# Decoder layer on eight cores: a low-rank term moved into the last down product, and the last norm split between two engines

### What is the reference?

```python
x = _layernorm(x + attn(x))                       # autocorrelation, top 6 lags
x = _layernorm(x + xattn(x, ctx, Wq, Wk, Wv, Wo))  # 16 heads, 4 kv heads
def _qlora_linear(x, wq, A, B):
    w = jnp.tile(wq, (1, 4))
    return x @ w.T + (x @ A.T @ B.T) * 0.5         # rank 2
def ffn(x):                                        # hidden 1376 = 4 quarters of 344
    gate = silu(_qlora_linear(x, w1q, a1, b1))
    up = _qlora_linear(x, w3q, a3, b3)
    return _qlora_linear(gate * up, w2q, a2, b2)
x = _layernorm(x + ffn(x))
```

### What was edited?

1. `b2` no longer goes to every partition by DMA; it becomes two rows (96 and 97) of the third chunk of `W2`. The two totals per row stand in columns 96 and 97 of the tile `TL`, which TensorE turns once and VectorE copies into rows 96 and 97 of the third chunk of `HFT`. The third chunk's two matmuls, with 98 rows, come last, behind the four of the other chunks and that turn. VectorE adds the down product to `XN2` itself.
2. VectorE adds the first two gated quarters (`H01`), so TensorE turns three tiles and not four. The first VectorE sum covers two quarters and comes ahead of `hidden(3)`.
3. Gate and up have a semaphore each, and each gate is finished ahead of its up.
4. The right half of the last norm is done by ScalarE: subtract the mean, then scale.
5. The three products on GpSimd have a buffer each, so the third does not wait for ScalarE's sum of the first.

```diff
-            def low_rank(q):
-                for w, b in ((0, g_b[q]), (1, u_b[q])):
-                    ins = pe.matmul(b[:, 0:FQ], TS[0:3 * LG, :], BS[0:3 * LG, w, q, :], start=False, stop=True)
-                ins.then_inc(gu_ps, 1)
+            def low_rank(q, w):
+                b, done = ((g_b, gate_ps), (u_b, up_ps))[w]
+                pe.matmul(b[q][:, 0:FQ], TS[0:3 * LG, :], BS[0:3 * LG, w, q, :], start=False, stop=True).then_inc(done, 1)
...
-            gate_up(2, (0,))
             pe.wait_ge(bs_spread, 6 * 16)
             pe.wait_ge(ts_lo, 1)
-            low_rank(0)
-            low_rank(1)
-            gate_up(2, (1,))
-            low_rank(2)
-            gate_up(3)
-            low_rank(3)
+            for q in range(2):
+                low_rank(q, 0)
+            for q in range(2):
+                low_rank(q, 1)
+            for q in (2, 3):
+                for w in range(2):
+                    gate_up(q, (w,))
+                    low_rank(q, w)
...
+            def down(n, c):
+                rows = FW[c] if c < FC - 1 else LOW_ROW + R
+                return pe.matmul(down_b[n][:, 0:HALF], HFT[0:rows, c, :], W2[0:rows, c, n * HALF:(n + 1) * HALF],
+                                 start=c == 0, stop=c == FC - 1)
+
             pe.wait_ge(silu_done, 2)
-            for q in range(4):
+            pe.wait_ge(h_folded, 1)
+            turn_hidden(H01, True, False)
+            for q in (2, 3):
                 pe.wait_ge(h_done, q + 1)
-                turn_hidden(Hb[:, q, :], q == 0, q == 3)
+                turn_hidden(Hb[:, q, :], False, q == 3)
             pe.wait_ge(loaded["w2"], 16)
             for n in range(2):
-                for c in range(FC):
+                for c in range(FC - 1):
                     if n == 0:
                         pe.wait_ge(hft_out, c + 1)
-                    ins = pe.matmul(down_b[n][:, 0:HALF], HFT[0:FW[c], c, :], W2[0:FW[c], c, n * HALF:(n + 1) * HALF],
-                                    start=c == 0, stop=c == FC - 1)
-                ins.then_inc(down_ps, 1)
+                    down(n, c)
+
+            pe.wait_ge(silu_done, 4)
+            pe.wait_ge(low_total, 1)
+            pe.transpose(tl_b[0:LOW_ROW + R, 0:ROWS], TL[:], EYE[:]).then_inc(tl_ps, 1)
+            pe.wait_ge(hft_out, FC)
+            pe.wait_ge(low_rows, 1)
+            for n in range(2):
+                down(n, FC - 1).then_inc(down_ps, 1)
...
             for q in range(4):
-                act.wait_ge(gu_ps, q + 1)
+                act.wait_ge(gate_ps, q + 1)
                 act.activation(SG[:, q, :], g_b[q][:, 0:FQ], ACT.Silu, scale=RSTD[:, 1, :]).then_inc(silu_done, 1)
...
             root(2)
-            act.wait_ge(normed, 3)
+
+            act.wait_ge(mean_negated, 1)
+            act.activation(ROWSB[:, HALF:D], ROWSB[:, HALF:D], ACT.Identity, bias=nm3[:]).then_inc(last_centred, 1)
+            act.wait_ge(last_centred, 1)
+            act.wait_ge(rstd_done, 4)
+            act.activation(ROWSB[:, HALF:D], ROWSB[:, HALF:D], ACT.Identity, scale=RSTD[:, 2, :]).then_inc(last_scaled, 1)
+            act.wait_ge(last_scaled, 1)
             act.dma_start(out[:, HALF:D], ROWSB[:, HALF:D]).then_inc(stored, 16)
...
-                if q >= 2:
-                    pool.wait_ge(low_summed, q - 1)
-                pool.tensor_tensor(PA[:, q % 2, :], Hb[:, q, :], A2[:, 1, q, :], ALU.mult).then_inc(low_prods, 1)
+                pool.tensor_tensor(PA[q], Hb[:, q, :], A2[:, 1, q, :], ALU.mult).then_inc(low_prods, 1)
...
+            dve.memset(TL[:], 0.0).then_inc(low_cleared, 1)
+            dve.memset(HFT[S:LOW_ROW, FC - 1, :], 0.0).then_inc(low_cleared, 1)
+            dve.memset(t2[:], 0.0).then_inc(low_cleared, 1)
...
-            for q in range(3):
-                hidden(q)
-
-            low_rank_sum(0, 0, 0)
+            hidden(0)
+            hidden(1)
+            dve.wait_ge(h_done, 2)
+            dve.tensor_tensor(H01, Hb[:, 0, :], Hb[:, 1, :], ALU.add).then_inc(h_folded, 1)
+            hidden(2)
+            low_rank_sum(0, 0, 0, 2)
             hidden(3)
-            low_rank_sum(1, 0, 1, 2)
-            low_rank_sum(2, 0, 3)
-            low_rank_sum(3, 1, 3)
+            dve.wait_ge(h_done, 4)
+            low_rank_sum(1, 0, 2, 2)
+            low_rank_sum(2, 1, 3, 1)
             settle()
-            link(dve.tensor_reduce(ts2[:, 0:1], t2[:, 0, 0:3], AX.X, ALU.add))
+            dve.wait_ge(low_summed, 3)
+            dve.tensor_reduce(TL[:, LOW_ROW:LOW_ROW + R], t2[:], AX.X, ALU.add).then_inc(low_total, 1)
+            dve.wait_ge(tl_ps, 1)
+            dve.tensor_copy(HFT[LOW_ROW:LOW_ROW + R, FC - 1, :], tl_b[LOW_ROW:LOW_ROW + R, 0:ROWS]).then_inc(low_rows, 1)
             dve.wait_ge(x2n_done, 1)
-            mark(dve.scalar_tensor_tensor(out=RES[:, 0, :], in0=B2[:, 0, :], scalar=ts2[:, 0:1], in1=XN2[:], op0=ALU.mult, op1=ALU.add))
-            dve.wait_ge(low_summed, 3)
-            link(dve.tensor_reduce(ts2[:, 1:2], t2[:, 1, :], AX.X, ALU.add))
-            cols = [slice(n * HALF, (n + 1) * HALF) for n in range(2)]
-            for c in cols:
-                dve.scalar_tensor_tensor(out=RES[:, 1, c], in0=B2[:, 1, c], scalar=ts2[:, 1:2], in1=RES[:, 0, c],
-                                         op0=ALU.mult, op1=ALU.add).then_inc(res_done, 1)
-            for n, c in enumerate(cols):
-                dve.wait_ge(res_done, n + 1)
+            for n in range(2):
+                c = slice(n * HALF, (n + 1) * HALF)
                 dve.wait_ge(down_ps, n + 1)
-                dve.tensor_tensor(ROWSB[:, c], down_b[n][:, 0:HALF], RES[:, 1, c], ALU.add).then_inc(rows_added, 1)
+                dve.tensor_tensor(ROWSB[:, c], down_b[n][:, 0:HALF], XN2[:, c], ALU.add).then_inc(rows_added, 1)
                 dve.wait_ge(rows_added, n + 1)
                 measure(2, n)
             aggregate(2)
+            dve.tensor_scalar(nm3[:], mv[:, 2, 0:1], -1.0, None, ALU.mult).then_inc(mean_negated, 1)
             rstd(2)
             norm_half(2, 0)
-            norm_half(2, 1)
```

More of the change, by code:

```diff
@@ L30 @@
 R = 2
+LOW_ROW = 96
 LG = 32
@@ L62, in dft_tables, with decoder_layer @@
     return fwd.astype(np.float32), inv.astype(np.float32), corr.astype(np.float32)
-def decoder_layer(nc, xT, xN, ctxT, wkT, wvT, wqT, woT, w13, w2T, a13, b13, a2, b2, fwd, inv, ctab, eye, out):
+def decoder_layer(nc, xT, xN, ctxT, wkT, wvT, wqT, woT, w13, w2T, a13, b13, a2, fwd, inv, ctab, eye, out):
     ctx = ExitStack()
@@ L99, in decoder_layer @@
         W2 = sb("W2", [FC, D])
-        A13, B13, B2 = sb("A13", [KD, 3 * LG]), sb("B13", [BW]), sb("B2", [R, D])
+        A13, B13 = sb("A13", [KD, 3 * LG]), sb("B13", [BW])
         B13H, B13L = sb("B13H", [BW], F32R), sb("B13L", [BW], F32R)
@@ L125, in decoder_layer @@
         SG, Hb, HFT = sb("SG", [4, FQ]), sb("Hb", [4, FQ]), sb("HFT", [FC, ROWS])
[L126 to L131, removed]
+        t2, TL = sb("t2", [R, 4]), sb("TL", [LOW_ROW + R])
+        PA = [PP[:].rearrange("p a b r -> p (a b r)")[:, q * FQ:(q + 1) * FQ] for q in range(2)] + [PR[:].rearrange("p a b r -> p (a b r)")[:, 0:FQ]]
+        H01 = XS[:].rearrange("p a b r -> p (a b r)")[:, 0:FQ]
+        nm3 = sb("nm3", [1])
+        UNUSED = [E1, WM, WF, VB[:].rearrange("p b f -> p (b f)"), QC[:].rearrange("p a b g s -> p (a b g s)"), CORR]
         bk = [bank(f"bank{i}") for i in range(8)]
@@ L138, in decoder_layer @@
             bk[3], bk[6], bk[6], [bk[0], bk[1], bk[2], bk[5]], [bk[7], bk[4], bk[6], bk[3]], [bk[7], bk[0], bk[1]], [bk[4], bk[6]])
+        tl_b = bk[5]
         names = ["xT", "xN", "ctx", "fwd0", "fwd1", "inv", "ctab", "eye", "wk", "wv"]
-        names += [f"wq{v}" for v in range(KV)] + [f"wo{v}" for v in range(KV)] + ["a13", "b13", "w13", "w2", "a2", "b2"]
+        names += [f"wq{v}" for v in range(KV)] + [f"wo{v}" for v in range(KV)] + ["a13", "b13", "w13", "w2", "a2"]
         loaded = {n: sem("in_" + n) for n in names}
@@ L164, in decoder_layer @@
         m4_ready = sem("m4_ready")
-        res_done, rows_added = sem("res_done"), sem("rows_added")
-        gu_ps, silu_done, h_done, hf_ps, hft_out, down_ps = (
-            sem("gu_ps"), sem("silu_done"), sem("h_done"), sem("hf_ps"), sem("hft_out"), sem("down_ps"))
+        rows_added, h_folded, low_cleared, low_total, tl_ps, low_rows = (
+            sem("rows_added"), sem("h_folded"), sem("low_cleared"), sem("low_total"), sem("tl_ps"), sem("low_rows"))
+        mean_negated, last_centred, last_scaled = sem("mean_negated"), sem("last_centred"), sem("last_scaled")
+        gate_ps, up_ps, silu_done, h_done, hf_ps, hft_out, down_ps = (
+            sem("gate_ps"), sem("up_ps"), sem("silu_done"), sem("h_done"), sem("hf_ps"), sem("hft_out"), sem("down_ps"))
         dch, ach, busy_set, eps_set = sem("dve_chain"), sem("act_chain"), sem("busy_set"), sem("eps_set")
@@ L204, in _ @@
             load("a2", A2[:], a2.unsqueeze(0).to_broadcast([P, R, 4, FQ]))
-            load("b2", B2[:], b2.unsqueeze(0).to_broadcast([P, R, D]))
```

(24 more changed lines are left out.)

### What does the profiler show before the change?

How to read it: one execution, slowest core, us unless ns; L and a number is a source line. 1 busy time by engine, 2 the same in 40 slices (tenths; PEclk the granted TensorE clock), 3 DMA queues, 4 the chain that set the end, 5 groups by cost and what they waited for, 6 DMA issues and landing times.

```text
span 78.0 us, 1496 instructions; the slowest of 8 cores (76.0 to 78.0 us)
## 1 busy us (share of the span) xinstructions
PE 67.9 (87%) x548; PEld 56.1 (72%) x548; DVE 42.2 (54%) x112; ACT 48.2 (62%) x121; POOL 32.2 (41%) x21
## 2 busy tenths in 40 slices
PE   3993499999999999999989999999999999999100
PEld 1372446799759999998969978787764999987000
DVE  1030079767870891345263756684217845899970
ACT  6142068591799709979997799993003597678010
POOL 6700000011007980592972954999960001970000
PEclk9999999999999999999999999999999999999995
DMA  0778999999999999962999955676100000000003
GB/s 4 261 98 212 309 326 305 300 330 349 306 337 322 356 344 329 363 246 72 279 333 292 283 168 158 172 199 194 38 0 0 0 0 0 0 0 0 0 0 135
DMA packets 4146, 14.46 MB, mean 185 GB/s; under 512 B 940, under 2 KB 1836, under 8 KB 3884
## 3 DMA queue, kind: packets, MB, share of 16 engines
q1 hardware_dynamic: 3996, 14.25, 58.9%
q10 hardware_dynamic: 144, 0.13, 0.5%
HBM read 14.05 MB, written 0.26 MB: 184 GB/s over the span
## 4 chain that ended last, share of the span: by engine, by line
PE 64%; DVE 12%; DMA 9%; ACT 8%; issue 3%; SPq 2%; DVEq 0%
PE bank L239 14%; PE bank L362 11%; DMA CT<-in_ctab 9%; PE bank L454 5%; PE bank L262 4%; PE bank L335 4%; PE bank L268 4%; PE bank L246 3%; PE bank L223 2%; PE bank L308 2%; PE bank L357 2%; PE bank L344 2%; ACT bank L607 2%; ACT WOH L589 2%; PE bank L230 2%
## 5 line engine op out<-in xcount | busy, mean ns | idle before, releaser
L690 POOL TENSOR_TENSOR WOL<-WO,WOH 128x1536 fp32r<-128x1536 f32 x4 | 13.9, 3464 | 8.5 <-ACT WOH L589 8.5
L262 PE MATMUL bank<-BUSY 128*128 128x512 bf16 x29 | 8.1, 435 | 1.2 <-DVE BUSY L746 1.2
L239 PE MATMUL bank<-XT,WQ 128*128 128x128 f32 x72 | 8.5, 275 | 0.0
L239 PEld LDWEIGHTS bank<-XT,WQ 128*128 128x128 f32 x72 | 8.3, 192 | 0.0
L512 ACT ACT_TABLE_LOAD x6 | 7.7, 1283 | 0.8 <-PEq L996 0.7
L702 POOL TENSOR_TENSOR PA<-Hb,A 128x344 f32<-128x344 f32 x3 | 3.7, 1230 | 8.2 <-DVE Hb L917 8.2
L262 PEld LDWEIGHTS bank<-BUSY 128*128 128x128 bf16 x29 | 3.0, 110 | 5.1 <-issue 1.9
L694 POOL TENSOR_TENSOR W13L<-W,WKVR 128x688 fp32r<-128x688 f32 (+1 forms) x2 | 6.3, 3158 | 0.1
L589 ACT ACTIVATE WOH<-WO 128x1536 fp32r<-128x1536 f32 x4 | 5.9, 1486 | 0.1
L670 POOL CAST B13H<-B 128x43 fp32r<-128x43 f32 x1 | 0.3, 336 | 13.6 <-DMA B<-in_b 13.6
L607 ACT ACTIVATE bank<-bank,nb 128x128 f32<-128x128 f32 x16 | 5.4, 341 | 0.6 <-DVE nb L823 0.5
(11 more groups left out here) (175 smaller groups left out, 173.9 us busy)
## 6 DMA issues: line engine op xcount, KB each, us to landing
WQ<-in_wqT SPq DMA_DIRECT2D x4, 768.0 KB, 15.2
WO<-in_woT SPq DMA_DIRECT2D x4, 768.0 KB, 22.3
W<-in_w SPq DMA_DIRECT2D x1, 1376.0 KB, 7.1
A<-in_a SPq DMA_DIRECT2D x1, 1376.0 KB, 17.6
WKV<-in_wkT SPq DMA_DIRECT2D x1, 768.0 KB, 9.3
WKV<-in_wvT SPq DMA_DIRECT2D x1, 768.0 KB, 11.2
W<-in_w2T SPq DMA_DIRECT2D x1, 768.0 KB, 9.9
IT<-in_inv SPq DMA_DIRECT2D x1, 512.0 KB, 9.8
```

What stands on the lines that cost most here:

```text
L239: ins = pe.matmul(dst[:, m * P:(m + 1) * P], wts[:, k, m * P:(m + 1) * P], act[:, k, :], start=i == 0, stop=i == KD - 1)
L262: pe.matmul(dst[:], BUSY[:, 0:P], BUSY[:], start=True, stop=True)
L690: pool.tensor_tensor(WOL[:, v], WO[:, v], WOH[:, v].bitcast(F32), ALU.subtract).then_inc(wo_lo, 1)
```

### What were the times without the change?

| what | value |
|---|---|
| time, median of 3 runs | 79.75 us (79.56 to 79.94) |
| the profiled execution's own time | 79.74 us |
| span of its slowest core (core 7) | 78.0 us |
| spans of the 8 cores | 76.0 to 78.0 us |
| busy in the span: PE, DVE, ACT, POOL | 67.9, 42.2, 48.2, 32.2 us |
| chain that ended last, by engine | PE 64%, DVE 12%, DMA 9%, ACT 8% |

### Did it help?

Run time went up by 1.0%.

The changed kernel took 80.5 us (median of 6 runs; the kernel before 79.59 us in the same comparison), a ratio of 1.0101 with an interval of 1.006 to 1.0142: about 0.8 us slower (by the interval 0.5 to 1.1 us). Ratios compare fast runs alone (one of the changed kernel's six, at 81.4 us, was slow), and the profile of the kernel with four turns, further down, is of a slow run, in which core 1 lost its time ahead of the middle norm.

A forecast was written before the change was run, and what follows sets the result against it. The prediction took VectorE's chain to end the last stage before the change, with a new round trip then behind TensorE's stream. First addition +0.2 us and last norm -0.25 us gave about nothing: 79.7 us, range 79.1 to 80.3.

The forecast's parts named there:

- What ends the stage before: Last stage, kernel before: VectorE's chain ends last, adding only at 72.29 us; TensorE's first half is done near 70.9 us.
- The first down matmul stays at 69.5 us: Last stage: the last gated quarter, and with it the first down matmul, comes no sooner than before, at about 69.5 us.
- The trip, from the first down matmul to the first addition: 3.0 us: Last stage: four matmuls at 0.47 us each, turn 0.25 us, copy with hand-overs 0.35 us, last matmul 0.5 us.
- The first addition 0.2 us later: Last stage, the addition that opens the last norm: at 72.5 us, 0.2 us later than before.
- The last norm 0.25 us shorter: From the statistics' merge to the issue of the right half's store: 1.55 us in place of 1.78 us.
- The strongest way to the other side: Last gated quarter 0.6 us later, VectorE's added operations held up beside GpSimd's products: 80.3 us; slower overall had chance 0.24.

The follow-up runs named there:

- the kernel with four turns: The changed kernel without VectorE's addition of two quarters, so that TensorE turns four quarters; ratio to the kernel before 1.0075 (1.0036 to 1.0113).

### Why was the prediction wrong?

The forecast was no change (79.7 us, 79.1 to 80.3, 0.43 for a time within 0.5%); the kernel became 1.0% slower, 80.5 us.

The main cause is the new round trip of the low-rank totals from VectorE through TensorE and back, ahead of the last two down matmuls. Put alone into the kernel before, it made it 0.8% slower (ratio 1.008, 1.0044 to 1.0115), and the right half's store was issued 0.60 us later, counted from the middle norm's merge of statistics, as all times below that name no other start. Undone alone in the changed kernel, with all the other parts kept (VectorE multiplies by b2 again), the time was that of the kernel before (0.9987, 0.9956 to 1.0018) and the first addition came 1.03 us sooner.

Why the trip costs: before, VectorE multiplied the totals by b2 while TensorE made the down product, and was the slower of the two. Its last 1.7 us (from the reduction of the sums to the first addition) were replaced by a wait for TensorE's four matmuls, the turn, the copy of two rows and the last matmul, 2.29 us with the trip put alone into the kernel before. In the changed kernel VectorE, relieved of its work, stands idle for 1.1 and 0.9 us in there.

Three steps of the forecast failed: it left the first down matmul where it was, and that came 0.50 us late; it priced the trip 0.33 us too low; and it counted 0.25 us for a shorter last norm, of which nothing reached the end. Together that is 1.08 us. The forecast's own sum was 0.05 us less than before, and the span ended 1.03 us later.

Point by point:

- **What ends the stage before.** The forecast read that VectorE's chain ends last and that the left half's down product waits. That was right: with b2 back on VectorE the down product started 0.47 us later than before, and the first addition stayed where it was (10.72 against 10.71 us).
- **The first down matmul stays at 69.5 us.** This step failed. It came at 8.42 us in place of 7.92 us, 0.50 us late. The forecast saw that the low-rank sum now stands ahead of the last gated quarter, but set the earlier gates and the saved turns against it in full, and gave the new addition of two quarters on VectorE no term. The addition took 0.96 us, and the sum 1.09 us where 0.86 us was forecast; both ran beside GpSimd's products. The last quarter started 0.93 us late (6.79 against 5.86 us); 0.50 us of that reached the down product. Not all of it did, as in the kernel before TensorE's twelve turns ran without a gap for 2.82 us from 66.66 us on: the nine turns of the first three quarters, 0.235 us each, ended by this estimate near 68.8 us, and the last quarter was ready at 68.01 us. Moving the last quarter ahead of the sum gave 0.61 us back, though it made the quarter 1.51 us sooner; leaving out the addition, with one more quarter to turn, gave 0.35 us.
- **The trip, from the first down matmul to the first addition: 3.0 us.** The mechanism was right, the size was not: 3.33 us. The four matmuls took 1.80 us (forecast 1.9), the turn and the copy up to the next matmul 72.41 - 71.65 = 0.76 us (forecast 0.6; of it 0.31 us up to the copy, put at 0.25, and 0.45 us from the copy on, put at 0.35, for which no row was given), the last matmul up to the addition 73.18 - 72.41 = 0.77 us (forecast 0.5). The forecast priced the last matmul by the spacing in a running stream, 0.47 us; here TensorE starts the matmul from idle and VectorE waits for it, so that its whole length and the hand-over show.
- **The first addition 0.2 us later.** It came 11.75 - 10.71 = 1.04 us later: 0.50 us from the late start of the stream, and 0.54 us from the trip (3.33 us where before took 2.79 us from the first down matmul to the addition).
- **The last norm 0.25 us shorter.** This step failed too. With the right half on ScalarE its store was issued 1.62 us behind the last merge of statistics in place of 1.79 us, 0.17 us sooner; ScalarE's pass over 256 columns took 0.51 us where 0.4 us was estimated from 0.71 us for 512, as half the columns do not take half the time. But the forecast counted to the issue of the store and not to its landing, and the store that was issued sooner took longer to land. In the view of the DMA issues the last figure is the time from issue to landing in us, in before and then in after:

```profile
out_rows<-ROWSB ACTq DMA_DIRECT2D x1, 128.0 KB, 1.8
...
out_rows<-ROWSB ACTq DMA_DIRECT2D x1, 128.0 KB, 2.0
```

  Counted from the last merge, the right half landed at 3.60 us in before and at 3.59 us in after, and the span ended at 4.00 and 3.98 us (medians of the eight cores). The left half's store is issued at 1.46 us in both kernels, and the right half lands 0.33 us behind the left in both. That the right half's data waited for the left's would fit this; no run separates the two stores, so the reason stays open.
- **The strongest way to the other side.** It was named: the last quarter comes 0.6 us late because VectorE's added operations are held up beside GpSimd's products, which was to give 80.3 us. It happened, with 0.93 us at the quarter and 0.50 us at the first down matmul; the time went beyond 80.3 us because the trip and the last norm fell short as well. It was given as a risk, though the trace of the kernel before holds a sign of it: two of its low-rank sums have one shape and read two tiles of SBUF, and in this timeline of before the first takes 0.55 us and the second 1.24 us:

```profile
65.92 3.67 POOL L702 TENSOR_TENSOR PA<-Hb,A 128x344 f32<-128x344 f32 x3 [8.16 <-DVE Hb L917]
...
66.67 0.55 DVE L912 SCALAR_TENSOR_TENSOR X1T<-Hb,A 128x344 f32<-128x344 f32 x1
...
68.72 1.24 DVE L912 SCALAR_TENSOR_TENSOR CORR<-Hb,A 128x344 f32<-128x344 f32 x1
```

Both lie under GpSimd's three products, which run from 65.92 to 69.59 us without a gap; the second sum, last in line there, ends only after the last product has (69.96 us). A third sum of that shape, behind the products, takes 0.51 us. The Trainium skill, page "SBUF — State Buffer", section "Who interferes with whom", says that a VectorE instruction with two SBUF inputs contends with a GpSimd instruction that reads SBUF, that the ports which the two share are an exclusive lock, and that the order of issue decides which of the two blocks. The traces agree: the addition took 0.96 us beside a product and 0.52 us with the products held back, while the gated quarters, one of whose inputs lies in PSUM, kept 0.56 to 0.58 us beside them. The products were held back in one run only, but all its eight cores show the 0.52 us.

In sum, at the last merge of statistics: +0.61 us for the trip (13.02 us with the trip alone against 12.41 us before) and +0.44 us for the late quarter that the trip lets through (first down matmul 8.42 us against 7.98 us with the trip alone), together 1.05 us, which is what was measured there (13.46 against 12.41 us). The split of the last norm took 0.17 us off the issue of the right store and 0.02 us off the end, so the span ended 1.03 us later.

### What carries over to other kernels?

Work taken off the engine that ends last is a gain only if what replaces it does not wait for the engine that it ran beside: here 1.7 us of VectorE work under TensorE's matmuls became 2.29 us in series with them. Price a trip between engines from the ready time of its input to the start of the next consumer, with the length of an unhidden matmul and the hand-overs, and not by the spacing of a running stream. Before adding an operation with two SBUF inputs to VectorE, look what GpSimd does at that time, and give it the longer of the durations that the trace already shows. Count a gain at the end of a kernel to the landing of its last store, and not to the issue: here 0.17 us gained at the issue was 0.02 us at the end.

### What did the runs show of the hardware that was not expected?

- A VectorE operation that is held up beside GpSimd shows no idle time in the timeline; it only gets longer (0.96 us against 0.52 us for one addition of 344 columns), and GpSimd's product is lengthened too when it comes second (1.54 us against 0.93 us for the shortest).
- ScalarE's pass over 256 columns took 0.51 us and over 512 columns 0.71 us, so that two such passes for one half of the norm take 1.02 us where VectorE needs 0.42 us for both operations in one. The right store was still issued 0.17 us sooner, as the first of them ran beside VectorE's own chain of small operations.
- A store of 128 KB that was issued 0.17 us sooner, 0.16 us and not 0.33 us behind another store of that size, landed no sooner: it took 2.0 us in place of 1.8 us.
- The copy of 2 partitions by 128 elements from PSUM took 0.30 us, about as long as VectorE's operations on 128 elements over 96 partitions (0.29 us).
